# One shared output bias folded into the routed experts' biases, with two bias buffers and moved waits

**Profiler page.** The page is one execution under the profiler, slowest core; times in us unless marked ns, Lnnn a source line. Parts: engine busy times, 40 slices in busy tenths (PEclk is TensorE's granted clock), DMA queues, the critical chain, the costliest instruction groups (busy, mean ns, idle before and its releaser), DMA issues.

```text
span 794.5 us, 21960 instructions
## 1 busy us (share of the span) xinstructions
PE 746.2 (94%) x6919; PEld 617.0 (78%) x6919; DVE 593.8 (75%) x1796; ACT 412.0 (52%) x936; POOL 228.7 (29%) x221
## 2 busy tenths in 40 slices
PE   3999999999788999999889999999999999999995
PEld 1677777777667887788778888888888889777773
DVE  4589999997858868788766666776667666777774
ACT  3577767765766656565643333333333334555552
POOL 2111011011111166555202233333333333433332
PEclk9999999999989999999999999999999999999998
DMA  5667897765362179888633445445443444445441
GB/s 142 174 173 164 212 228 173 185 143 101 66 186 67 46 234 283 267 255 274 201 89 69 64 69 69 63 62 66 65 65 66 65 67 69 70 69 74 72 67 22
DMA packets 163123, 97.29 MB, mean 122 GB/s; under 512 B 105260, under 2 KB 158408, under 8 KB 163016
## 3 DMA queue, kind: packets, MB, share of 16 engines
q1 hardware_dynamic: 149720, 78.81, 40.9%
q0 software_dynamic: 13296, 17.09, 12.7%
HBM read 38.73 MB, written 36.15 MB: 94 GB/s over the span
## 4 chain that ended last, share of the span: by engine, by line
PE 80%; DVE 8%; DMA 4%; issue 3%; ACT 2%; SPq 2%; POOL 0%; DVEq 0%; ACTq 0%
PE bank_kv L1387 8%; PE bank_kv L1388 8%; PE bank_kv L1389 8%; PE bank L1366 5%; PE bank_st L1366 5%; PE bank L1364 5%; PE bank L1365 5%; PE bank_st L1364 5%; PE bank_st L1365 5%; PE bank_kv L1485 5%; PE bank_kv L1380 5%; PE bank_st L1464 3%; PE bank_st L1445 3%; PE bank L1492 2%; PE bank_kv L1381 2%
## 5 line engine op out<-in xcount | busy, mean ns | idle before, releaser
L1387 PE MATMUL bank_kv<-w_parts,expert_buffers 128*128 (+1 forms) x656 | 179.7, 274 | 11.0 <-DVE expert_buffers L1008 8.1
L747 ACT ACTIVATE expert_buffers<-bank_st,bias_columns 128x256 f32<-128x256 f32 (+1 forms) x248 | 107.8, 437 | 150.8 <-DVE expert_buffers L1008 72.1
L1388 PE MATMUL bank_kv<-w_parts,expert_buffers 128*128 (+1 forms) x656 | 179.4, 273 | 0.4 <-issue 0.4
L1389 PE MATMUL bank_kv<-w_parts,expert_buffers 128*128 (+1 forms) x656 | 179.4, 273 | 0.0
L747 ACT ACTIVATE expert_buffers<-bank,bias_columns 128x256 f32<-128x256 f32 (+1 forms) x246 | 106.9, 437 | 132.1 <-PE bank L1366 87.0
L1008 DVE SCALAR_TENSOR_TENSOR expert_buffers<-expert_buffers 128x256 f16<-128x256 f32 x328 | 139.2, 425 | 32.0 <-ACT expert_buffers L753 13.4
L1007 DVE TENSOR_SCALAR expert_buffers<-expert_buffers 128x256 f16<-128x256 f32 x260 | 82.4, 317 | 73.1 <-ACT expert_buffers L747 62.9
L667 POOL DMA_INDIRECT out<-expert_buffers,token x71 | 118.2, 1665 | 17.3 <-issue 15.8
L1364 PE MATMUL bank<-expert_buffers,w_parts 128*128 128x256 f16 (+1 forms) x368 | 87.2, 248 | 3.6 <-DMA expert_buffers<-rows_by_expert 3.6
L1366 PE MATMUL bank<-expert_buffers,w_parts 128*128 128x256 f16 (+1 forms) x368 | 87.3, 248 | 0.0
L1365 PE MATMUL bank<-expert_buffers,w_parts 128*128 128x256 f16 (+1 forms) x368 | 87.2, 248 | 0.0
(11 more groups left out here) (212 smaller groups left out, 1562.1 us busy)
## 6 DMA issues: line engine op xcount, KB each, us to landing
rows_by_expert<-w_parts SPq DMA_DIRECT2D x12, 795.0 KB, 5.3
expert_buffers<-in_L_ffn_bproj SPq DMA_DIRECT2D x46, 128.0 KB
stage_w<-in_L_ffn_Wfc SPq DMA_DIRECT2D x9, 512.0 KB
stage_w<-in_L_ffn_Wproj SPq DMA_DIRECT2D x9, 512.0 KB
rows<-in_x SPq DMA_DIRECT2D x16, 256.0 KB, 4.9
x_residual<-rows SPq DMA_DIRECT2D x16, 256.0 KB, 2.6
expert_buffers<-x_residual SPq DMA_DIRECT2D x16, 256.0 KB
out<-expert_buffers SPq DMA_DIRECT2D x16, 256.0 KB
```

The lines of the kernel that those rows point to most:

```text
L747: act.activation(spare[:, at], hid_of(c)[:, 0:width(G)], ACT.Gelu_apprx_tanh, bias=bias, scale=UNSCALE).then_inc(s["gelu_done"], 1)
L1387: pe.matmul(y, g[:, 0, tile(t)], w_hi, start=f == 0 and t == 0, stop=False, skip_group_check=True)
L1388: pe.matmul(y, g[:, 0, tile(t)], w_lo, start=False, stop=False, skip_group_check=True)
L1389: op = pe.matmul(y, g[:, 1, tile(t)], w_hi, start=False, stop=f == FC - 1, skip_group_check=True)
```

**Starting point.**

| what | value |
|---|---|
| device time, median of 3 | 797.63 us |
| profiled execution, its own time | 796.23 us |
| its span in the trace | 794.5 us |
| PE (TensorE matmuls) busy | 746.2 us, 94% |
| DVE (VectorE) busy | 593.8 us, 75% |
| ACT (ScalarE) busy | 412.0 us, 52% |
| POOL (GpSimd) busy | 228.7 us, 29% |
| share of the chain that ended last | PE 80%, DVE 8%, DMA 4%, issue 3% |
| granted clock, mean | 0.992 |

**Reference program.**

```python
x = x + attn(layernorm(x), W)
x = x + xattn(layernorm(x), ctx, ctx, Wq, bq, Wk, bk, Wv, bv)
# the experts, on xf = layernorm(x):
shared = new_gelu(xf @ Wfc_s + bfc_s) @ Wproj_s + bproj_s
topk_p, topk_i = top_k(softmax(xf @ Wr), 2)
topk_p = topk_p / sum(topk_p)
routed = sum over e of (new_gelu(xf @ Wfc[e] + bfc[e]) @ Wproj[e] + bproj[e]) * gate[:, e]
x = x + shared + routed
```

**Patch.** The shared expert's bias is no longer added in the shared blocks: it is loaded once (`b2_shared`) and added to the bias of each routed block, in one VectorE instruction in slot 5 (slot 4 in the blocks of 128 rows), ahead of that block's own evacuation. A shared block is evacuated in one instruction of 512 columns, without a bias and straight with the residual. The routed biases have two buffers. The first two `load_xT` stand before the last shared block's loads. The last sequence's `store_x2` stands before `load_half(1, 2)`, its split is in slot 10 and no longer 8, the counts and the routing are two slots later, the sends are spread over 80 slots and no longer 74, and in PE's last attention step `up(0, 0, E, 5)` and `down(0, 0, E, 2)` stand before the logits of sequence 13.

```diff
@@ -39,7 +39,7 @@
 LAG = 4
 CONVERT_AT = (6, 12) + tuple(46 + 11 * n // 2 for n in range(13)) + (120,)
 FILL = 6
-NORM_SLOT, LOGIT_SLOTS, TOP_SLOT, COUNT_SLOT, ROUTE_SLOT = 7, (11, 16), 17, 25, 26
+NORM_SLOT, PARTS_SLOT, LOGIT_SLOTS, TOP_SLOT, COUNT_SLOT, ROUTE_SLOT = 7, 10, (11, 16), 17, 27, 28
 ROUTE_PARTS = ((3,), (4,), (5, 6), (7,), (8,), (0, 1), (2, 9), (10,), (11, 12), (13,), (14,), (15,), (16, 17), (18, 19))
 SLOTS = 4
 
@@ -66,7 +66,7 @@
     SCALE = float(D) ** -0.5 / (A_SCALE * A_SCALE)
     assert 2 * E == NSH
     PADS = 3
-    SEND_FROM, SEND_SLOTS = 5, 74
+    SEND_FROM, SEND_SLOTS = 5, 80
     PAD_STEPS = (ROW_TILES + PADS * TB - 1) // (PADS * TB)
     assert FULL == 25 and HALF == 21 and PAD_STEPS < B
     assert S == 256 and D == 256 and H == 1024 and CK <= P
@@ -154,8 +154,9 @@
         g32 = [cut(256) for _ in range(2)]
         gs = [cut(256).bitcast(F16).rearrange("p (l n) -> p l n", l=2) for _ in range(4)]
         ybuf = [cut(512).rearrange("p (t n) -> p t n", t=TB) for _ in range(2)]
-        b2blk = cut(256)
+        b2_of = [cut(256), sb("b2_second", [P, D], F32)[:, :]]
         meta = cut(MW * TB).rearrange("p (t w) -> p t w", t=TB)
+        b2_shared = sb("b2_shared", [P, D], F32)
         gate = [sb(f"gate{i}", [P, TB], F32) for i in range(2)]
         token = [sb(f"token{i}", [P, TB], I32) for i in range(SLOTS)]
 
@@ -322,7 +323,7 @@
                      "logits_done top_step below_set w1_hi w2_hi w1_lo w2_lo "
                      "route_step route_iota exp_gate counts_done picked_ready routed rows_sent "
                      "up_done gelu_done g_hi g_hi_act g_ready down_done y_read y_ready "
-                     "meta_taken carried meta_loaded xT_loaded0 xT_loaded1 xh_loaded0 xh_loaded1 xh_loaded2 xh_loaded3 x2blk_loaded b2_loaded "
+                     "meta_taken carried meta_loaded xT_loaded0 xT_loaded1 xh_loaded0 xh_loaded1 xh_loaded2 xh_loaded3 x2blk_loaded b2_loaded0 b2_loaded1 b2_shared_loaded b2_added "
                      "y_stored0 y_stored1 y_added y_part").split():
             s[name] = sem(name)
 
@@ -491,6 +492,9 @@
                 elif i == 8:
                     sp.wait_ge(s["w2_lo"], 1)
                     sp.dma_start(stage2[:, :, :], w2_shared[1]).then_inc(s["w2_loaded"], 16)
+                elif i == LAST:
+                    sp.dma_start(b2_shared[:, :], bproj_s.rearrange("(a n) -> a n", a=1).broadcast_to([P, D]))\
+                        .then_inc(s["b2_shared_loaded"], 16)
                 if i > 0:
                     load_x(i + 3)
                 if live(i - 4):
@@ -520,15 +524,15 @@
                 step(i)
             load_half(0, 2)
             turn_third(LAST - 1)
+            store_x2(LAST)
             sp.wait_ge(s["k2v2_done"], B)
             load_half(1, 2)
-            store_x2(LAST)
 
             def load_b2(G, e):
 
-                sp.wait_ge(s["y_read"], G)
-                src = bproj_s.rearrange("(a n) -> a n", a=1) if isinstance(e, int) else bproj[ds(e, 1)]
-                sp.dma_start(b2blk, src.broadcast_to([P, D])).then_inc(s["b2_loaded"], 16)
+                if G > NSH + 1:
+                    sp.wait_ge(s["y_read"], G - NSH - 1)
+                sp.dma_start(b2_of[G % 2], bproj[ds(e, 1)].broadcast_to([P, D])).then_inc(s[f"b2_loaded{G % 2}"], 16)
 
             def finish_shared(G, parity):
 
@@ -541,7 +545,6 @@
                 else:
                     sp.wait_ge(s["y_ready"], G)
                 sp.dma_start(x2blk, tiles_of(x2_dram, G)).then_inc(s["x2blk_loaded"], 16)
-                load_b2(G, E)
                 if not (isinstance(G, int) and G == 0):
                     finish_shared(G - 1, 1 - parity)
 
@@ -579,10 +582,10 @@
                 return sp.value_load(blk_expert[0:1, ds(n, 1)], min_val=0, max_val=E - 1)
 
             load_rows(0)
+            load_xT(0)
+            load_xT(1)
             shared_block(NSH - 1, (NSH - 1) % 2)
-            load_xT(0)
             load_rows(1)
-            load_xT(1)
             load_b2(NSH, expert_of(0))
             finish_shared(NSH - 1, (NSH - 1) % 2)
             load_rows(2)
@@ -861,7 +864,7 @@
                         convert_last(half, w1, stage_of(half)[0], "w1_", "w1_hi")
                     if (half := converting(c, 4)) is not None:
                         convert_last(half, w2, stage_of(half)[1], "w2_", "w2_hi")
-                    if c == NORM_SLOT + 1:
+                    if c == PARTS_SLOT:
                         high_third(LAST)
 
             stream(act, body)
@@ -1215,7 +1218,7 @@
             def evacuate(G, parity, shared, prior=None):
 
                 dve.wait_ge(s["down_done"], FC * (G + 1))
-                dve.wait_ge(s["b2_loaded"], 16 * (G + 1))
+                b2blk = b2_of[G % 2]
 
                 if not (isinstance(G, int) and G == 0):
                     if isinstance(G, int) and G in (NSH, NSH + 1):
@@ -1225,24 +1228,27 @@
                             dve.wait_ge(s[f"y_stored{parity}"], 16 * prior)
                     else:
                         dve.wait_ge(s["y_added"], sent(G - (NSH + 1)))
+                if not shared:
+                    dve.wait_ge(s["b2_added"], G - NSH + 1)
                 if G >= FIRST_HALF:
                     y = ybuf[parity][:, 0, :]
                     chain(dve.scalar_tensor_tensor(y, ysum[parity][:, 0, :], UNSCALE, b2blk, ALU.mult, ALU.add),
                           "y_part", G - FIRST_HALF + 1)
                     dve.scalar_tensor_tensor(y, ysum[parity][:, 1, :], UNSCALE, y, ALU.mult, ALU.add)\
                         .then_inc(s["y_read"], 1)
-                    dve.wait_ge(s["y_read"], G + 1)
+                    dve.wait_ge(s["y_read"], G - NSH + 1)
                     dve.tensor_scalar(y, y, gate[parity][:, 0:1], None, ALU.mult).then_inc(s["y_ready"], 1)
                     return
-                for t in range(TB):
-                    op = dve.scalar_tensor_tensor(ybuf[parity][:, t, :], ysum[parity][:, t, :], UNSCALE, b2blk,
-                                                  ALU.mult, ALU.add)
-                op.then_inc(s["y_read"], 1)
-                dve.wait_ge(s["y_read"], G + 1)
                 if shared:
                     dve.wait_ge(s["x2blk_loaded"], 16 * (G + 1))
-                    dve.tensor_tensor(ybuf[parity], ybuf[parity], x2blk, ALU.add).then_inc(s["y_ready"], 1)
+                    dve.scalar_tensor_tensor(ybuf[parity], ysum[parity], UNSCALE, x2blk, ALU.mult, ALU.add)\
+                        .then_inc(s["y_ready"], 1)
                 else:
+                    for t in range(TB):
+                        op = dve.scalar_tensor_tensor(ybuf[parity][:, t, :], ysum[parity][:, t, :], UNSCALE, b2blk,
+                                                      ALU.mult, ALU.add)
+                    op.then_inc(s["y_read"], 1)
+                    dve.wait_ge(s["y_read"], G - NSH + 1)
                     for t in range(TB):
                         op = dve.tensor_scalar(ybuf[parity][:, t, :], ybuf[parity][:, t, :], gate[parity][:, t:t + 1], None, ALU.mult)
                     op.then_inc(s["y_ready"], 1)
@@ -1281,7 +1287,7 @@
                     if c == NORM_SLOT:
                         dve.wait_ge(s["rstd_ready"], LAST + 6)
                         layer_norm(2, LAST)
-                    elif c == NORM_SLOT + 1:
+                    elif c == PARTS_SLOT:
                         low_third(LAST)
                     elif TOP_SLOT <= c < TOP_SLOT + 8:
                         top_two(c - TOP_SLOT)
@@ -1297,6 +1303,11 @@
                             split_last(half, w2, stage_of(half)[1], "w2_hi", "w2_lo", chunk)
                         if c == FC * NSH - 1:
                             split_last(NSH - 1, w2, flat_stage[1], "w2_hi", "w2_lo", chunk)
+                    if f == 5 - G // FIRST_HALF * 1 and G >= NSH:
+                        if G == NSH:
+                            dve.wait_ge(s["b2_shared_loaded"], 16)
+                        dve.wait_ge(s[f"b2_loaded{G % 2}"], 16 * ((G - NSH) // 2 + 1))
+                        dve.tensor_tensor(b2_of[G % 2], b2_of[G % 2], b2_shared[:, :], ALU.add).then_inc(s["b2_added"], 1)
                     if f == (6 if G < FIRST_HALF else 7) and next_kind(G, routed) == "routed":
 
                         n = G + (1 - NSH)
@@ -1370,7 +1381,7 @@
                 c = FC * G + f
                 got(pe, "g_ready", c)
                 if f == 0 and not (isinstance(G, int) and G < 2):
-                    pe.wait_ge(s["y_read"], G - 1)
+                    pe.wait_ge(s["y_ready" if G - 2 < NSH else "y_read"], G - 1 if G - 2 < NSH else G - 1 - NSH)
                 g = gs[f % 4]
                 if G >= FIRST_HALF:
                     g = gs[(c - FC * FIRST_HALF) // 2 % 4][:, :, f % 2 * P:f % 2 * P + P]
@@ -1524,14 +1535,14 @@
                     op.then_inc(s["k2v2_done"], 1)
                 if isinstance(i, int) and i == 1:
                     fold_weights()
+                if i == LAST + 2:
```

(5 more changed lines are left out.)

**After the run.** Slower: a run takes 5.9% more time than it did.

The change made the kernel slower: 844.3 us (median of 8 runs, 843.25 to 846.82) against 797.65 us in the same session, a ratio of 1.0586 with a 95% interval of 1.0572 to 1.0601. The profiled execution after has a span of 842.1 us against 794.5 us, 47.6 us more.

What follows compares the result with a forecast made beforehand. Behind the attention steps TensorE was taken to bound the kernel, so time moves by its lost waits: 3.6 + 2.3 + 1.7 + 0.8 + 1.5 + 1.0 = 10.9 us, taken as 9.5, giving 788.1 us, range 784.0 to 793.0.

Steps and rivals of the forecast that it cites:

- in the blocks of 128 rows the load arrives barely ahead of the sum: Blocks of 128 rows: the bias load was to land just before the added bias sum of some 0.4 us on DVE.
- The adverse case: 21 blocks of 128 rows: sum waits for its load, holds splits; PE loses 0.7 us each, 802 us; slower 0.04.
- the first routed rows turned earlier: First routed rows: with their transposing DMA ahead of a waiting load, PE's wait goes, 3.6 us gained.
- the last sequence's store moved ahead: Last sequence's store, late behind two weight loads: stored first and needed two slots later, 2.3 of PE's 2.5 us gained.
- the counts two slots later: Counts at L1593: two slots later removes most of PE's 2.0 us wait, 1.7 us gained.
- TensorE's new order before the logits: L1433: PE's new order removes most of a 1.6 us wait, part perhaps taken back before scores; 0.8 us gained.
- The one-pass evacuation: Shared blocks: one pass replaces DVE's 0.75 and 0.69 us, about 0.7 us less; 1.5 us back from waits at L1387.
- What the second buffer saves at the end of the kernel: Kernel's end: DVE idles 2.02 us for the last bias; two buffers bring it early, about 1.0 us gained.
- The 46 added sums: Added bias sums of some 0.4 us each, on a DVE with slack.

**Why the prediction was wrong.**

**The main cause.** In the blocks of 128 rows (each cut into 8 slots), VectorE works in order and waits in slot 4, at the new sum of the two biases, for a bias load that it doesn't need until it evacuates the block in slot 5 of the next one. That load stands in SyncE's queue behind a row load that waits for a copy by VectorE in slot 7 of the block before. The wait closes a loop of 8.95 us a block, where a block took 5.39 us before with TensorE busy throughout, and the stage takes 64.8 us more. Of these TensorE is idle for 46.6 us, in waits for the splits behind the sum; most of the rest is the same matmuls at a mean granted clock of 0.88 and not 1.00. With the sum moved one block later, in front of its reader, and nothing else changed, the kernel takes 775.7 us where the change takes 844.3 us and the kernel before 797.6 us. With the sum left in place and the load put ahead of the row load in the queue, it takes 779.7 us.

**The step that failed: "in the blocks of 128 rows the load arrives barely ahead of the sum".** No row stood behind this step. It could hold only if the load is issued about when its buffer is free, after the evacuation in slot 5. The step left out the order of the queue: a row load, which waits for a copy in slot 7, and a transposing DMA stand ahead. The issue comes 3.7 us after the buffer is free (724.43 against 720.70 us in one lap), and the load then misses the sum by 3.8 us in the mean of the 21 blocks. With the load moved ahead of the row load, it arrives 0.2 to 1.1 us behind the sum in 14 of the 20 blocks that the new order reaches and in time in the other six, and TensorE hardly feels it; so "barely" was nearly right, for another kernel.

**The adverse case was named and mis-sized.** It had the right wait, the sum waiting for its load and holding the splits, with a loss of 0.7 us a block, 15 us in all, and a time of 802 us. The loss was 8.95 - 5.39 = 3.6 us a block. The case had no loop: the 0.7 us a block had no row behind them and were charged to each block by itself. Here each late sum delays the copy that releases the next load, so the delay isn't absorbed but sets the period. Its chance of 0.04 was far too small for a step on which 21 blocks hung and whose margin was itself called bare.

**The gains were real, and larger than forecast.** Their sum was put at 10.9 us and cut to 9.5; with the loop opened the change gains 22 us (775.7 against 797.7).
- Four terms were put at 3.6 + 2.3 + 1.7 + 0.8 = 8.4 us: the first routed rows turned earlier, the last sequence's store moved ahead, the counts two slots later, and TensorE's new order before the logits. With these moves and without the bias part the kernel adds its first routed block 11.9 us earlier, and takes 784.9 us in all. Of the 11.9 us, 7.5 are idle time of TensorE, close to the 8.4. The waits went nearly as forecast for the store (8.1 to 5.8 us at its line) and the counts (2.0 us, gone); in place of the 3.6 us for the first rows TensorE waits 1.1 us for ScalarE; and the new order gave nothing, with 0.7 us less before the logits and 0.7 us more before the scores. The other 4.4 us are shorter matmuls at a higher granted clock (0.98 before, 1.00 without the bias part, from 200 us to that add), for which the sum had no term, so that part of the gain is luck.
- The one-pass evacuation was put at 1.5 us and is the term that was mis-sized most. It does save about 0.8 us of VectorE for a shared block (0.68 us for 0.75 and 0.69 us), and together with the bias load that the shared blocks no longer need it brings the first routed add 8.1 us earlier. Sixteen times 0.8 us is 12 us, so about two thirds of the work saved reached the time. That so much of it counts fits a VectorE that was 81% busy between 240 and 395 us before, and is argued, not shown. TensorE's waits there for the splits fall from 5.8 to 1.4 us, and those that the profile puts down to "issue" from 1.8 to 0.5 us at the same line; to count only the waits for VectorE undercounted the term.
- What the second buffer saves at the end of the kernel was put at 1.0 us and came to 0.3 us. VectorE no longer waits for the last bias, but GpSimd's last output add then waits 1.3 us for the one before it to land, so a wait behind it took over. From TensorE's last matmul to the end of the span it took 9.3 us before and 9.0 us after.

**Work against waits.** The 46 added sums take VectorE what was forecast, some 0.4 us each (0.42 us measured). As work they cost the stage of 128 rows nothing: with the sum moved one block later VectorE is 80% busy there and TensorE throughout, and the stage takes 111.0 us against 111.3 us before the change.

**What to carry to other kernels.**

When a wait is moved, look up two times for it: when the awaited transfer is really issued, which is after everything that stands ahead of it in its queue with the waits of those, and when the waiting engine now reaches the wait. Then ask whether the issue depends on that engine; if it does, a late transfer is not absorbed by slack but sets the period of the loop, at full price in each round. A second buffer takes away only one condition of a load, and the next one, here the queue's order, then decides. Work on the loaded data belongs right in front of the reader, or the load ahead of everything in the queue that waits for something later. The Trainium skill, page "DMA: Bandwidth & Descriptors", section "Rules for kernel authors", advises to issue a DMA early, compute, and wait on its semaphore late. These runs agree: waiting one block later, with the loads in the same order, was worth 68.6 us.

**What the runs showed of the hardware.**

In an issuing queue that works in order, a load that was free at 720.70 us left at 724.43 us, because a load ahead of it waited and a transposing DMA (1.23 us of issue) stood between them. A broadcast load of 128 KB took 3.2 us in the mean of 18 (2.9 to 4.9 us) from its issue to the sum that waited for it when it followed the issue of a transposing DMA, and 4.0 us in the mean of 18 (3.0 to 5.6 us) when such a DMA was issued 0.4 us behind it. To issue the load earlier was thus worth 0.5 us a block, and not the 1.25 us of the issue it passed. An evacuation from PSUM of 512 columns took VectorE 0.68 us, two of 256 columns 0.75 us. TensorE's granted clock was 1.00 (the upper of its two levels, 2.4 GHz) in the stage of 128 rows as long as it ran through, and 0.88 in the mean once it paused up to 4.3 us in its blocks; 1193 matmuls took 100.0 us at the one and 1153 took 118.1 us at the other.
